# Causal attention with a value filter: the output tile ahead of the transposes, and one value tile of the next batch ahead of output tile 6

## The chip, the cores and the metric

The kernel runs on one core of a Trainium2 chip. The metric is the device time in microseconds of one execution. The core's engines run side by side and wait for each other by semaphores: TensorE (PE), VectorE (DVE), ScalarE (ACT), GpSimd (POOL), and SyncE (SP), which here issues every DMA. Each engine works through its own instructions in the order in which they are written.

## The reference

```python
B, S, D = (8, 1024, 512)
qkv = x @ W_qkv + b_qkv
q, k, v = jnp.split(qkv, 3, axis=-1)
scores = jnp.einsum('bid,bjd->bij', q, k) * (1.0 / np.sqrt(d))
scores = jnp.where(jnp.tril(jnp.ones((s, s), bool)), scores, -jnp.inf)
A = jax.nn.softmax(scores, axis=-1)
C = w0 * v_prev + w1 * v + w2 * v_next        # v shifted by one row down and up
out = jnp.einsum('bij,bjc->bic', A, C)
out = out - diagA[:, :, None] * (w2 * v_next)
x = _layernorm(x + out)
...
h = jax.nn.gelu(jnp.einsum('bsd,fd->bsf', x, _ternary(W1)) + b1, approximate=False)
x = _layernorm(x + jnp.einsum('bsf,df->bsd', h, _ternary(W2)) + b2)
```

## The kernel before

Two stages follow each other: attention with its layer norm, batch by batch (`attention`), and the MLP in chunks of 512 rows (`mlp`). The change touches the first only. Matmul operands are split into a high and a low part, and each product is the sum of three (high x high, high x low, low x high).

Seven of the eight batches are turns of a hardware loop (`batches`, line 324), the eighth is written out with `last=True`. A batch has eight row tiles `it` of 128 rows. Per tile the work is:

- PE: `v_tile(it + 3)`, twelve matmuls for a value tile; `scores(it)`; `transposes(it - 1)`, which turns the probabilities of the row before; `values(it - 2)`, output tile it-2, 3 matmuls for each of its it-1 blocks. Ahead of it = 0 and it = 4 stand four y tiles each (`y_half`), y(h, e), twelve matmuls each; they are what the scores are made from.
- ACT: `c_high` (high part of the filtered values), `probs_hi(it - 1)` (high part of the transposed row, L642), the exponential of row it (L611), `scale_diag(it - 1)` (L653), `normalize(it - 3)` (L659). It also makes the high part of y (L601) and, in `split_x`, of the next batch's x (L593).
- DVE: `v_out` (L764), `c_add` (L801), `row_max` (L792, L794), `row_scales(it - 1)` (L769 to L775), `probs_low(it - 1)` (L784), `c_low(it)` (L806), `shift_of(it - 3)` (L827), `residual(it - 2)` (L814 and the statistics behind it). It also makes the low part of y (`y_low`, L753) and of x (`split_x`, L747).
- POOL: `inv_std(it - 3)` (L713, L716), `taps_of(it + 1)` (L692 to L700), `rest(it - 1)` (L708), which waits for `scale_diag(it - 1)`.
- SP: the shifted copies of each value tile, the rows of x in and out, and the next batch's x.

Two PSUM banks (`main_ps`) take y tiles, value tiles and output tiles in turn. Their order is the list of `bank_order`: each name has a number, its parity the bank, and the product may start only when the DVE has taken what stood two numbers before (`main_free`, `main_taken`). Two more banks (`tr_ps`) take the transposes.

At the end of a loop batch PE runs values(6), transposes(7), the value tiles 0 to 2 of the next batch ("next"), values(7). A next value tile waits for `xT_ready`, that is for DVE's `split_x` of the quarter of x that it reads; quarter 0 holds tiles 0 and 1. On the DVE `split_x` of quarters 0 and 1 stands behind `row_scales(7)` and `shift_of(5)`; on ACT it stands behind `scale_diag(6)` and `normalize(4)`. `shift_of(5)` waits for POOL's `inv_std(5)`, which stands behind `rest(6)`.

Of the kernel before, what the change touches and what calls it, by code (L numbers as in the profile page):

```python
# [42 lines left out]
LEAD = 3  # L43
# [16 lines left out]
def bank_order(last):  # L60


    order = []
    for it in range(NT):
        if it % (NT // 2) == 0:
            order += [("y", it // (NT // 2), e) for e in range(KD)]
        if it + LEAD < NT:
            order.append(("v", it + LEAD))
        if it >= 2:
            order.append(("av", it - 2))  # L70
    order.append(("av", NT - 2))
    if not last:
        order += [("next", i) for i in range(LEAD)]
    return order + [("av", NT - 1)]


# [14 lines left out]
def tr_use(name):  # L91
    return TR_USE[name] % 2, TR_USE[name] // 2
# [17 lines left out]
def build(nc, x, xT, wqT, wkT, wv, bq, bv, taps, w1T, b1, w2T, b2, ident, causal, out):  # L110
# [136 lines left out]
    def attention(block):  # L247
# [206 lines left out]
        def _(pe):  # L454
# [43 lines left out]
            def scores(b, it, last):  # L498
                if it % (NT // 2) == 0:

                    for e in (KD - 2, KD - 1):
                        wait_taken(pe, b, ("y", it // (NT // 2), e), last)


                if it % 2 == 1:
                    pe.wait_ge(xT_ready, b * NXC + it * P // XC + 1)
                q = slice(it % (NT // 2) * P, (it % (NT // 2) + 1) * P)
                ps = score_ps[it % 2][:, score_at(it):]
                for a, z in score_spans(it):
                    mm = product(ps[:, a:z], [(y[:, e, q], r[:, e, a:z]) for e in range(KD) for y, r in (  # L510
                        (yT_hi, xT_hi), (yT_hi, xT_lo), (yT_lo, xT_hi))])
                mm.then_inc(score_full[it % 2], 1)

            def values(b, i, last):
                s = main_free(b, ("av", i), last)

                for g in range(i // 4 + 1):
                    t, k = tr_use((i, g))
                    pe.wait_ge(tr_taken[t], b * TR_PER + k + 1 + FREE)
                pe.wait_ge(c_ready, b * NT + i + 1 + FREE)  # L520
                product(main_ps[s], [(p[:, i % 2, j * P:(j + 1) * P], c[:, j, :]) for j in range(i + 1)
                                     for p, c in ((pT_hi, c_hi), (pT_hi, c_lo), (pT_lo, c_hi))]).then_inc(
                                         main_full[s], 1)

            def batch(b, last):
                for it in range(NT):
                    if it % (NT // 2) == 0:
                        y_half(b, it // (NT // 2), last)
                    if it + LEAD < NT:
                        v_tile(b, it + LEAD, ("v", it + LEAD), b, last)  # L530
                    scores(b, it, last)
                    if it >= 1:
                        transposes(b, it - 1)
                    if it >= 2:
                        values(b, it - 2, last)
                values(b, NT - 2, last)
                transposes(b, NT - 1)
                if last:


                    pe.wait_ge(ones_set, 1)
                    pe.wait_ge(abs_summed, 2 * SUMS)
                    pe.matmul(score_ps[0][:, 0:2 * SUMS], ones[:], abs_sum[:], start=True, stop=True).then_inc(
                        sum_full, 1)
                    first_chunk()
                else:
                    for i in range(LEAD):
                        v_tile(b + 1, i, ("next", i), b, last)
                values(b, NT - 1, last)

# [192 lines left out]
        def _(dve):  # L743
# [22 lines left out]
            def row_scales(b, i):  # L766

                dve.wait_ge(probs_ready, b * NT + i + 1)
                dve.reciprocal(inv_sum[:, i:i + 1], row_sum[:, i:i + 1]).then_inc(sum_inv, 1)  # L769
                dve.tensor_tensor_reduce(out=diag_junk[:], in0=probs[:, i % 2, i * P:(i + 1) * P],  # L770
                                         in1=identity[:], scale=1.0, scalar=0.0, op0=ALU.mult, op1=ALU.add,
                                         accum_out=diag[:, i:i + 1]).then_inc(diag_done, 1)
                dve.wait_ge(sum_inv, b * NT + i + 1)
                dve.wait_ge(diag_done, b * NT + i + 1)
                dve.tensor_scalar(neg_diag[:, i:i + 1], diag[:, i:i + 1], inv_sum[:, i:i + 1], -1.0, ALU.mult,  # L775
                                  ALU.mult).then_inc(coef_ready, 1)

            def probs_low(b, i):
                for g in range(i // 4 + 1):
                    s, _ = tr_use((i, g))  # L780
                    n = min(4 * g + 4, i + 1) - 4 * g
                    span = slice(4 * g * P, (4 * g + n) * P)
                    dve.wait_ge(thi_done, b * len(TR_USE) + TR_USE[i, g] + 1)
                    dve.tensor_tensor(pT_lo[:, i % 2, span], tr_ps[s][:, 0:n * P], pT_hi[:, i % 2, span],  # L784
                                      ALU.subtract).then_inc(tr_taken[s], 1)
# [18 lines left out]
            def c_low(b, i):  # L804
                dve.wait_ge(chi_done, b * NT + i + 1)
                dve.tensor_tensor(c_lo[:, i, :], c_sum[:, i % 2, :], c_hi[:, i, :], ALU.subtract).then_inc(  # L806
                    c_ready, 1)

            def residual(b, i, last):

                s, _ = main_use(("av", i), last)
                wait_full(dve, b, ("av", i), last)
                dve.wait_ge(rest_ready, b * NT + i + 1)
                dve.scalar_tensor_tensor(out=rows[:, i % 4, :], in0=main_ps[s], scalar=inv_sum[:, i:i + 1],  # L814
                                         in1=rows[:, i % 4, :], op0=ALU.mult, op1=ALU.add).then_inc(
                                             main_taken[s], 1)
                wait_taken(dve, b, ("av", i), last)
                dve.bn_stats(bn[:, i, :], rows[:, i % 4, :]).then_inc(bn_done, 1)

                dve.wait_ge(bn_done, b * NT + i + 1)  # L820
                dve.memset(wait_cell[:], 0.0)
                dve.bn_aggr(mean_var[:, i, :], bn[:, i, :]).then_inc(stats_ready, 1)
# [12 lines left out]
            def batch(b, last):  # L835
                for it in range(NT):
                    if it % (NT // 2) == 0:
                        for e in range(KD):
                            y_low(b, it // (NT // 2), e, last)
                    if it + LEAD < NT:  # L840
                        v_out(b, it + LEAD, ("v", it + LEAD), b, last)
                    c_add(b, it)
                    row_max(b, it)
                    if it >= 1:
                        row_scales(b, it - 1)
                        probs_low(b, it - 1)
                    c_low(b, it)
                    if it >= 3:
                        shift_of(b, it - 3)
                    if it >= 2:  # L850
                        residual(b, it - 2, last)
                row_scales(b, NT - 1)
                shift_of(b, NT - 3)
                if last:
                    residual(b, NT - 2, last)
                    probs_low(b, NT - 1)
                    thresholds()
                    ternary(dve, 0, 0)

                    for d in range(KD):  # L860
                        dve.wait_ge(t_hi_done, d + 1)
                        dve.tensor_tensor(x1T_lo[:, 0, d, :], first_ps[d], x1T_hi[:, 0, d, :],
                                          ALU.subtract).then_inc(x1T_ready[d % 2], 1)
                    ternary(dve, 0, 1)
                    residual(b, NT - 1, last)
                    ternary(dve, 0, 2)
                    ternary(dve, 1, 0)
                else:
                    for c in range(2):
                        split_x(b + 1, c)  # L870
                    residual(b, NT - 2, last)
                    probs_low(b, NT - 1)
                    for i in range(LEAD):
                        if i < 2:
                            split_x(b + 1, 2 + i)
                        v_out(b + 1, i, ("next", i), b, last)
                    residual(b, NT - 1, last)
                normalize(b, NT - 2)
                normalize(b, NT - 1)
# [303 lines left out]
```

## Time and profile before

| | |
|---|---|
| median of 3 runs | 1820.06 us (1815.94 to 1826.68) |
| the profiled execution, time | 1824.65 us |
| its span, first to last instruction | 1822.8 us |
| mean granted clock of PE | 0.990 |
| PE matmuls | 1779.2 us busy, 98% of the span |
| DVE / ACT / POOL | 1041.5 / 523.1 / 646.4 us busy |
| chain of work that ended last | PE 86%, POOL 5%, DVE 5%, DMA 2% |
| attention stage | to about 850 us of the span |

The chain is followed back from the last instruction: each step goes to what released it. PE's idle times are few, so each one shows as a row of its own. The granted clock is PE's, as a share of full speed.

### The profile page before, as it was taken

The page shows a single profiled execution, that of the slowest core. Times are in us where ns is not written, and L with a number is a line of the kernel's source. Part 1 is how long each engine was busy: PE and PEld are TensorE (multiplying, and loading weights), DVE is VectorE, ACT ScalarE, POOL GpSimd, SP SyncE. Part 2 cuts the span into 40 slices and gives each one's busy share as a digit, 9 for nine tenths or more (in the row PEclk, how much of TensorE's full clock was granted, in tenths as well). Part 3 has the DMA queues.
Part 4 walks back from the last instruction along what each step waited for, and adds up shares of the span by engine and source line. Part 5 has one row for each costly group of instructions (what it writes and reads, how often), then busy time and mean ns, then how long its engine had stood idle before and what let it go on. Part 6 is the DMA issues. An engine that isn't in the chain of part 4 may idle for free.

```text
span 1822.8 us, 23884 instructions
## 1 busy us (share of the span) xinstructions
PE 1779.2 (98%) x8258; PEld 1480.8 (81%) x8258; DVE 1041.5 (57%) x2064; ACT 523.1 (29%) x855; POOL 646.4 (35%) x647
## 2 busy tenths in 40 slices
PE   9999999999999999888999999999999999999998
PEld 6787888888888888776888888888888888888886
DVE  3666765665666766557955444544455445544554
ACT  2342424233332424353222222222222221222121
POOL 2648466574747584563012110211021102110220
PEclk9999999999999999998999999999999999999999
DMA  7224141424223241548010011001110111011101
GB/s 232 78 82 144 58 161 63 148 71 136 74 92 124 72 153 58 194 140 283 1 47 19 29 46 46 23 23 46 46 35 11 46 46 46 0 46 46 46 1 46
DMA packets 75134, 139.24 MB, mean 76 GB/s; under 512 B 11616, under 2 KB 13920, under 8 KB 74592
## 3 DMA queue, kind: packets, MB, share of 16 engines
q1 hardware_dynamic: 75104, 138.85, 22.8%
q8 instruction: 17, 0.28, 0.1%
q14 instruction: 13, 0.11, 0.0%
HBM read 71.71 MB, written 33.55 MB: 58 GB/s over the span
## 4 chain that ended last, share of the span: by engine, by line
PE 86%; POOL 5%; DVE 5%; DMA 2%; issue 1%; SPq 1%; ACT 0%; POOLq 0%; DVEq 0%
PE psum L458 32%; PE psum L997 25%; PE psum L1011 25%; PE psum L982 1%; PE psum L494 1%; POOL v_next L697 1%; POOL c_sum L692 1%; POOL v_prev L694 1%; POOL v_prev L700 1%; PE psum L568 1%; DVE c_sum L801 1%; DMA stage<-x_scratch 1%; DVE c_lo L806 1%; POOL rows L708 1%; DVE diag_junk L770 0%
## 5 line engine op out<-in xcount | busy, mean ns | idle before, releaser
L997 PE MATMUL psum<-x1T_hi,weights 128*128 128x512 f32 x1024 | 405.0, 396 | 0.9 <-issue 0.9
L1011 PE MATMUL psum<-w2t,hid_hi 128*128 128x512 f32 x1024 | 399.7, 390 | 4.0 <-DVE hid_lo L1097 4.0
L1011 PE MATMUL psum<-w2t,hid_lo 128*128 128x512 f32 x1024 | 399.6, 390 | 0.0
L997 PE MATMUL psum<-x1T_lo,weights 128*128 128x512 f32 x1024 | 399.5, 390 | 0.0
L1046 ACT ACTIVATE hid<-psum,b_col 128x512 f32<-128x512 f32 x256 | 176.6, 690 | 659.0 <-PE psum L997 654.4
L1095 DVE CAST hid_hi<-hid 128x512 fp32r<-128x512 f32 x256 | 121.7, 475 | 366.5 <-ACT hid L1046 366.5
L1064 POOL TENSOR_TENSOR stage<-stage,b_row 128x512 f32<-128x512 f32 x64 | 91.1, 1454 | 473.9 <-DVE x1T_lo L1090 473.9
L1011 PEld LDWEIGHTS psum<-w2t,hid_hi 128*128 128x128 f32 x1024 | 192.8, 188 | 45.2 <-issue 4.7
L1011 PEld LDWEIGHTS psum<-w2t,hid_lo 128*128 128x128 f32 x1024 | 192.8, 188 | 40.1
L997 PEld LDWEIGHTS psum<-x1T_hi,weights 128*128 128x128 f32 x1024 | 192.8, 188 | 39.7 <-issue 1.3
L997 PEld LDWEIGHTS psum<-x1T_lo,weights 128*128 128x128 f32 x1024 | 192.8, 188 | 38.4
L1097 DVE TENSOR_TENSOR hid_lo<-hid,hid_hi 128x512 fp32r<-128x512 f32 x256 | 191.9, 750 | 8.8
L458 PE MATMUL psum<-xT_hi,weights 128*128 128x512 f32 x512 | 168.8, 404 | 18.9 <-DVE rows L814 18.9
L458 PE MATMUL psum<-weights,xT_hi 128*128 128x512 f32 x512 | 168.6, 395 | 4.8 <-DVE yT_lo L753 4.8
L708 POOL TENSOR_TENSOR rows<-rows,v_next 128x512 f32<-128x512 f32 x64 | 87.8, 1372 | 173.8 <-ACT v_next L653 167.2
L1068 POOL TENSOR_TENSOR var_eps<-mean_var,pool_const 128x1 f32<-128x1 f32 x64 | 22.2, 346 | 340.2 <-DVE mean_var L1111 340.2
L458 PEld LDWEIGHTS psum<-xT_hi,weights 128*128 128x128 f32 x512 | 99.7, 195 | 44.1 <-DVE rows L814 22.3
L458 PE MATMUL psum<-xT_hi,yT_lo 128*128 128x512 f32 (+2 forms) x384 | 131.0, 341 | 0.0
L458 PE MATMUL psum<-xT_lo,yT_hi 128*128 128x512 f32 (+2 forms) x384 | 130.7, 340 | 0.0
L458 PE MATMUL psum<-xT_hi,yT_hi 128*128 128x512 f32 (+2 forms) x384 | 130.6, 340 | 0.0
L458 PEld LDWEIGHTS psum<-weights,xT_hi 128*128 128x128 f32 x512 | 96.9, 189 | 25.1 <-DVE yT_lo L753 5.2
L458 PE MATMUL psum<-c_hi,pT_hi 128*128 128x512 f32 x288 | 117.3, 407 | 0.0
(91 smaller groups left out, 2702.4 us busy)
## 6 DMA issues: line engine op xcount, KB each, us to landing
rows<-x_in SPq DMA_DIRECT2D x64, 256.0 KB, 2.9
x_scratch<-rows SPq DMA_DIRECT2D x64, 256.0 KB, 2.1
stage<-x_scratch SPq DMA_DIRECT2D x16, 1024.0 KB, 5.5
out<-stage SPq DMA_DIRECT2D x15, 1024.0 KB, 4.4
v_prev<-v SPq DMA_DIRECT2D x64, 224.0 KB, 2.6
v_next<-v SPq DMA_DIRECT2D x64, 224.0 KB, 2.5
stage<-xT_in SPq DMA_DIRECT2D x7, 2048.0 KB, 10.0
stage<-w1T_in SPq DMA_DIRECT2D x4, 1024.0 KB, 7.0
```

The lines of the kernel that those rows point to most:

```text
L458: mm = pe.matmul(dst, w, r, start=(n == 0), stop=(n == len(pairs) - 1))
L494: mm = pe.transpose(tr_ps[s][:, (j % 4) * P:(j % 4 + 1) * P], probs[:, i % 2, j * P:(j + 1) * P], identity[:])
L568: mm = pe.matmul(psum[:, e, :], wqT_raw[:, c, e * P:(e + 1) * P], wkT_raw[:, c, :], start=(c == 0), stop=(c == KD - 1))
L692: pool.tensor_tensor(c_sum[:, i % 2, :], v[:, i % 4, :], tap_row[:, 1, :], ALU.mult).then_inc(scaled_v, 1)
L708: pool.tensor_tensor(rows[:, i % 4, :], rows[:, i % 4, :], v_next[:, i % 4, :], ALU.add).then_inc(rest_ready, 1)
L997: mm = pe.matmul(main_ps[f % 2], w1t[:, d, f * P:(f + 1) * P], part[:, u, d, :], start=(d == 0 and part is x1T_hi), stop=(d == KD - 1 and ...
L1011: mm = pe.matmul(out_ps[t], part[:, f % 4, t * P:(t + 1) * P], w2t[:, f, :], start=(f == 0 and part is hid_hi), stop=(f == KF - 1 and part ...
L1046: act.activation(hid[:, f % 2, :], main_ps[f % 2], ACT.Gelu, bias=b1_col[:, f:f + 1]).then_inc(gelu_done[f % 2], 1)
L1064: pool.tensor_tensor(x1[:, u, t, :], x1[:, u, t, :], b2_row[:], ALU.add).then_inc(biased, 1)
L1068: pool.tensor_tensor(var_eps[:, t:t + 1], mean_var[:, t, 1:2], pool_const[:, 0:1], ALU.add).then_inc(var2_done, 1)
L1095: dve.tensor_copy(hid_hi[:, f % 4, :], hid[:, f % 2, :]).then_inc(hid_hi_done, 1)
L1097: dve.tensor_tensor(hid_lo[:, f % 4, :], hid[:, f % 2, :], hid_hi[:, f % 4, :], ALU.subtract).then_inc(hid_ready[f % 2], 1)
```

## The change

On PE, `values(it - 2)` goes ahead of `transposes(it - 1)` in every row tile. In loop batches, value tile 0 of the next batch goes ahead of values(6); tiles 1 and 2 stay ahead of values(7). `bank_order` gets the same place for ("next", 0). On DVE, `c_low(it)` and `residual(it - 2)` go ahead of `probs_low(it - 1)` and `shift_of(it - 3)`; at the end of a loop batch `v_out` of next tile 0 goes ahead of residual(6), and `split_x` of quarters 2 and 3 stands ahead of `v_out` of tiles 1 and 2. ACT's, POOL's and SP's instructions keep their order.

```diff
@@ bank_order
         if it >= 2:
             order.append(("av", it - 2))
+    if not last:
+        order.append(("next", 0))
     order.append(("av", NT - 2))
     if not last:
-        order += [("next", i) for i in range(LEAD)]
+        order += [("next", i) for i in range(1, LEAD)]
@@ PE, batch
                     scores(b, it, last)
+                    if it >= 2:
+                        values(b, it - 2, last)
                     if it >= 1:
                         transposes(b, it - 1)
-                    if it >= 2:
-                        values(b, it - 2, last)
+                if not last:
+                    v_tile(b + 1, 0, ("next", 0), b, last)
                 values(b, NT - 2, last)
                 transposes(b, NT - 1)
...
-                    for i in range(LEAD):
+                    for i in range(1, LEAD):
                         v_tile(b + 1, i, ("next", i), b, last)
                 values(b, NT - 1, last)
@@ DVE, batch
                         row_scales(b, it - 1)
+                    c_low(b, it)
+                    if it >= 2:
+                        residual(b, it - 2, last)
+                    if it >= 1:
                         probs_low(b, it - 1)
-                    c_low(b, it)
                     if it >= 3:
                         shift_of(b, it - 3)
-                    if it >= 2:
-                        residual(b, it - 2, last)
...
                         split_x(b + 1, c)
+                    v_out(b + 1, 0, ("next", 0), b, last)
                     residual(b, NT - 2, last)
                     probs_low(b, NT - 1)
-                    for i in range(LEAD):
-                        if i < 2:
-                            split_x(b + 1, 2 + i)
+                    for i in range(1, LEAD):
+                        split_x(b + 1, 1 + i)
                         v_out(b + 1, i, ("next", i), b, last)
```

The line numbers of the changed kernel are 2 higher on PE and 4 higher on DVE. PE at the end of a loop batch, before: the last matmuls of values(6), transposes(7) (x8), the wait for `xT_ready` (ISA), tile 0 of the next batch.

```order
L458 MATMUL psum<-c_hi,pT_hi 128x512
L458 MATMUL psum<-c_lo,pT_hi 128x512
L458 MATMUL psum<-c_hi,pT_lo 128x512
L494 MATMUL psum<-identity,probs 128x128 x8
L481 ISA
L458 MATMUL psum<-weights,xT_hi 128x512
L458 MATMUL psum<-weights,xT_lo 128x512
```

PE at the end of a loop batch, changed: the last matmuls of values(5), transposes(6) (x7), the same wait, tile 0.

```order
L460 MATMUL psum<-c_hi,pT_hi 128x512
L460 MATMUL psum<-c_lo,pT_hi 128x512
L460 MATMUL psum<-c_hi,pT_lo 128x512
L496 MATMUL psum<-identity,probs 128x128 x7
L466 REGISTER_ALU
L483 ISA
L460 MATMUL psum<-weights,xT_hi 128x512
L460 MATMUL psum<-weights,xT_lo 128x512
```

The wait and the tile have moved from behind transposes(7) to behind transposes(6), and values(6) with its 21 matmuls from ahead of them to behind.

DVE in row tile 7, before, from probs_low(6) on:

```order
L784 TENSOR_TENSOR pT_lo<-psum,pT_hi 128x512
L784 TENSOR_TENSOR pT_lo<-psum,pT_hi 128x384
L806 TENSOR_TENSOR c_lo<-c_sum,c_hi 128x512
L827 TENSOR_SCALAR shift_row<-mean_var,rstd 128x1
L814 SCALAR_TENSOR_TENSOR rows<-psum,inv_sum,rows 128x512
L818 BN_STATS bn<-rows 128x6
L821 MEMSET wait_cell 128x1
L822 BN_AGGR mean_var<-bn 128x2
```

The same eight instructions in the changed kernel:

```order
L810 TENSOR_TENSOR c_lo<-c_sum,c_hi 128x512
L818 SCALAR_TENSOR_TENSOR rows<-psum,inv_sum,rows 128x512
L822 BN_STATS bn<-rows 128x6
L825 MEMSET wait_cell 128x1
L826 BN_AGGR mean_var<-bn 128x2
L788 TENSOR_TENSOR pT_lo<-psum,pT_hi 128x512
L788 TENSOR_TENSOR pT_lo<-psum,pT_hi 128x384
L831 TENSOR_SCALAR shift_row<-mean_var,rstd 128x1
```

probs_low(6) and shift_of(4) now stand behind residual(5) and its statistics. Row tile 3, ahead of y_low(1,0), has the same move with residual(1), probs_low(2) and shift_of(0).

## Rows read from the trace of the kernel before

**Rows 1.** Waits of PE over the span: us in total, times, longest.

```profile
PE psum L458 <- DVE rows L814: 18.9, 8, 4.7
PE psum L458 <- DVE yT_lo L753: 4.8, 1, 4.8
...
PE psum L560 <- DMA stage<-x_scratch: 2.4, 1, 2.4
```

**Rows 2.** Timeline, PE, batch end: start, us, engine, line, op, out<-in, count, idle.

```profile
515.90 0.93 PE L494 MATMUL psum<-identity,probs 128*128 128x128 f32 x7
516.58 0.48 PE L458 MATMUL psum<-c_hi,pT_hi 128*128 128x512 f32 x1
...
525.54 1.03 PE L494 MATMUL psum<-identity,probs 128*128 128x128 f32 x8
526.33 0.48 PE L458 MATMUL psum<-weights,xT_hi 128*128 128x512 f32 x1
```

**Rows 3.** Timeline, DVE, the same batch end.

```profile
518.16 1.15 DVE L784 TENSOR_TENSOR pT_lo<-psum,pT_hi 128x512 fp32r<-128x512 f32 x2
519.23 0.68 DVE L806 TENSOR_TENSOR c_lo<-c_sum,c_hi 128x512 fp32r<-128x512 f32 x1
...
520.97 0.75 DVE L814 SCALAR_TENSOR_TENSOR rows<-psum,inv_sum,rows 128x512 f32<-128x512 f32 x1 [0.94 <-PE psum L458]
...
523.62 0.21 DVE L827 TENSOR_SCALAR shift_row<-mean_var,rstd 128x1 f32<-128x1 f32 x1 [0.38 <-POOL rstd L716]
523.86 2.36 DVE L747 TENSOR_TENSOR xT_lo<-stage,xT_hi 128x1024 fp32r<-128x1024 f32 x2
```

**Rows 4.** Timeline, ACT, the same batch end.

```profile
516.54 0.97 ACT L642 CAST pT_hi<-psum 128x512 fp32r<-128x512 f32 x2 [2.70 <-PE psum L494]
517.69 1.12 ACT L611 ACTIVATE probs<-psum,neg_max 128x1024 f32<-128x1024 f32 x1 [0.19 <-DVE neg_max L794]
...
518.80 0.71 ACT L653 ACTIVATE v_next<-v_next,neg_diag 128x512 f32<-128x512 f32 x1
...
520.79 1.98 ACT L593 CAST xT_hi<-stage 128x1024 fp32r<-128x1024 f32 x2
```

**Rows 5.** Timeline, POOL, row tiles 6 and 7 of that batch.

```profile
512.59 0.64 POOL L713 TENSOR_TENSOR var_eps<-mean_var,pool_const 128x1 f32<-128x1 f32 x1
513.30 0.55 POOL L716 TENSOR_TENSOR rstd<-var_eps,pool_const 128x1 f32<-128x1 f32 x1
519.59 1.47 POOL L708 TENSOR_TENSOR rows<-rows,v_next 128x512 f32<-128x512 f32 x1 [5.74 <-ACT v_next L653]
```

**Rows 6.** Stretches behind waits: us, PE busy (matmuls), granted clock, DMA share, GB/s.

```profile
69.82:72.55 2.73, 2.73 (x7) 0.50 0.01 3
...
476.99:479.72 2.73, 2.73 (x12) 1.00 0.00 0
...
755.55:759.92 4.37, 4.37 (x13) 0.63 0.00 0
```

**Rows 7.** Timeline, PE, y(1,1) in the middle of that batch.

```profile
476.99 0.50 PE L458 MATMUL psum<-xT_hi,weights 128*128 128x512 f32 x1 [1.84 <-DVE rows L814]
```

**Rows 8.** Timeline, DVE, around residual(1).

```profile
474.70 0.55 DVE L784 TENSOR_TENSOR pT_lo<-psum,pT_hi 128x384 fp32r<-128x384 f32 x1
475.17 0.98 DVE L806 TENSOR_TENSOR c_lo<-c_sum,c_hi 128x512 fp32r<-128x512 f32 x1
...
476.20 0.73 DVE L814 SCALAR_TENSOR_TENSOR rows<-psum,inv_sum,rows 128x512 f32<-128x512 f32 x1
...
477.80 0.75 DVE L753 SCALAR_TENSOR_TENSOR yT_lo<-psum,u_col,yT_hi 128x512 fp32r<-128x512 f32 x1
```

**Rows 9.** Timeline, ACT, normalize(0) and y(1,0).

```profile
476.31 0.81 ACT L659 ACTIVATE rows<-rows,shift_row,rstd 128x512 f32<-128x512 f32 x1 [0.71 <-DVE shift_row L827]
477.03 0.67 ACT L601 ACTIVATE yT_hi<-psum,u_col 128x512 fp32r<-128x512 f32 x1
```

**Rows 10.** Timeline, POOL, beside c_low(3).

```profile
474.27 1.34 POOL L694 TENSOR_TENSOR v_prev<-v_prev,tap_row 128x512 f32<-128x512 f32 x1
```

## The prediction

> **What bounds the kernel now.** I first read who TensorE (PE) waited for [rows 1]. In the attention stage it never stops but for a handful of waits, so every microsecond by which they grow or shrink moves the end. The largest are eight waits, one a batch, for line 814: the DVE's output tile i-2 (`residual`). The second row is the wait of the first MLP transposes for their data, which can hide a delay of the last batch.
>
> All times below are those of the fifth batch unless another is named; all seven loop batches run the same code. At its end PE runs scores(7), transposes(6), values(5), values(6), transposes(7) and the three value tiles of the next batch without a pause [rows 2]. From there: transposes(6) take 516.58 - 515.90 = 0.68 us; the 39 matmuls of values(5) and values(6) take 525.54 - 516.58 = 8.96 us, 0.23 each, so 4.13 for the 18 of values(5) and 4.82 for the 21 of values(6); transposes(7) take 0.79. The first value tile of the next batch starts at 526.33, and what it needs, the low half of the next x (`xT_lo`, L747), was started at 523.86 and its first quarter done about 1.2 us later, at 525.1 [rows 3]. So its slack is only about 1.2 us. That is the number on which the case turns.
>
> **The end of a loop batch.** PE now runs scores(7), values(5), transposes(6), tile 0 of the next batch, values(6). Tile 0 stands 4.82 + 0.79 = 5.6 us earlier in its queue than before: scores(7) end at 515.90, values(5) at 520.03, transposes(6) at 520.71. What the tile waits for does not come earlier. It comes later:
> - ACT copies the transposed row 6 before it takes the exponential of row 7. The copy starts 0.64 us after the transposes begin and takes 0.97 [rows 2, 4]; it moves by the 4.13 of values(5) to 520.67 and ends at 521.64. The exponential, ready for its input since 517.69, starts then, and `scale_diag(6)` follows 518.80 - 517.69 = 1.11 later, at 522.7, ending 0.71 later, at 523.4.
> - POOL's `rest(6)` waits for `scale_diag(6)` and takes 1.3 to 1.5 [rows 5]; with 1.4 it ends at 524.8. Behind it in POOL's queue is `inv_std(5)`, 0.64 + 0.08 + 0.55 = 1.27 when it follows at once [rows 5]: 526.1. Its input is there long before: DVE's residual(5) starts 0.26 behind values(5), as it did (520.97 against 520.71), so at 520.3, and its chain lasts 1.6 (worked out below, in the middle of a batch).
> - DVE: `probs_low(6)` follows that chain at 521.9 and lasts 1.1; `shift_of(4)` and `row_scales(7)` are through by 523.8. Then `shift_of(5)` waits for POOL until 526.1, and split_x(next, 0) is queued right behind it: from its start to the split's is 523.86 - 523.62 = 0.24 [rows 3], so 526.35, plus 1.2 for the quarter, 527.55.
> - ACT's own half of the split is not last: `normalize(4)` at 523.3, split 0.72 later (as `normalize(0)` below), done at 525.0 by 0.99 a quarter [rows 4].
>
> So tile 0 starts at about 527.6, and PE idles 527.6 - 520.7 = **6.9 us**. Everything behind it is then covered: values(6) has its inputs since 523; `v_out` 0 is done some 4 us before tile 1 needs the bank; split 2 now stands behind probs_low(7), so `v_out` 1 ends about 1.4 us before values(7) wants its bank. SP's shifts of tile 0 start about 2 us later than before by the clock on the wall, but earlier against values(7), behind which alone POOL takes them up, so the next batch starts in the same relation of engines, 6.9 us late. Seven times: **48.3**. Bounds of the stall: without POOL's part, ACT's split at 525.0 and 1.2 of DVE give 5.6; with the slowest `rest` and 0.5 of further waiting, 7.5. I take 6.9, since each step of it has a row.
>
> **The clock behind it.** The stretches behind the waits for line 814 [rows 6]: in the first batch the granted clock was 0.50 and only 7 matmuls started in the time of twelve; in the fifth it was 1.00. Of the seven loop batches four read under 1.00 (the first is shown) and three 1.00 (the first of them is shown). Behind the last batch's 4.8 us for `yT_lo` [rows 1] a tile of twelve took 4.37 instead of 2.73, which is 1.64 lost. 0.50 is the lower of the two levels, 1.2 GHz. A stall of 6.9 should cost that 1.6 each time: 7 x 1.6 = **11.2**; between 0 and 12.
>
> **The middle of a batch** (y(1,1) waits for residual(1)) [rows 7 to 10]. DVE now runs c_low(3), residual(1), probs_low(2), shift_of(0). Two removed predecessors, 0.47 + 0.13 = 0.60, would bring residual(1) to 475.60. But c_low would start at 474.70 beside POOL's L694, which holds until 475.61. In the trace c_low took 0.98 there and ended 0.54 after POOL's instruction, while with POOL idle it took 0.68 [rows 3, 8, 10]. If it waits for POOL it still ends at 476.15, and residual(1) moves from 476.20 to 476.07: 0.13. The Trainium skill, "SBUF — State Buffer", section "SBUF: two separate sides", calls the port pair of VectorE and GpSimd an exclusive lock, held for a whole instruction once the vector instruction has two SBUF inputs. By that rule the gain here is 0.13, and by a mere slowdown it would be nearer 0.60.
>
> What comes next is worse. DVE's chain of residual(1) is 477.80 - 476.20 = 1.60; from 476.07 probs_low(2) starts at 477.67 and shift_of(0) ends at 478.34. ACT's `normalize(0)` waits for it, and ahead of the high half of y(1,0) it takes 0.72; that half ends 0.67 later and DVE's low half 0.75 later [rows 8, 9], at 480.6. Its bank is what y(1,2) needs, and PE wants that at 476.86 + 2.73 = 479.6. So a new wait of 1.0 us stands behind one that is 0.13 shorter: +0.9 where the clock was full, -0.1 in the four batches whose y(1,1) ran slowly and hid it: **+2.2** in seven batches. Bounds: -4.2 (0.60 seven times) and +8 (three more clock drops on top).
>
> **Elsewhere in the loop** the old order has room: for i = 4 to 6 the delayed transposes finish 4 to 5 us of scores ahead of the values that need them, against about 2.6 us of copies and subtraction. I count nothing.
>
> **The last batch** has no next tile; values(6) comes right behind transposes(6) and waits for probs_low(6), now behind residual(5): by the steps above 521.9 + 1.1 = 523.0 against 520.7, 2.4 us with the hand-over, and up to 1.6 of clock. The first MLP transposes waited 2.4 us for their data [rows 1], which absorbs part unless the load too is late (it is issued behind ACT's sums, which move back as well). Between 1.6 and 4.0; with 0.4 for its middle I take **2.2**.
>
> **Sum.** 48.3 + 11.2 + 2.2 + 2.2 = 64 us slower. The profiled execution took 1824.65 us (span 1822.8), 0.25% above the median of the runs, 1820.06; so about 1888.6 for such an execution and 1884 as a median.
>
> **Rivals.**
> 1. Faster than before. Place: the start of the next batch's tile 0. If the split of x were done when transposes(6) end, nothing would wait there, and residual(i-2) ahead of probs_low would shorten eight waits by 0.60 and spare the four slow clocks of 1.6: 1820 - 4.8 - 6.4 = 1809. It decides from the point at which the chain from scores(7) to the first quarter of `xT_lo` is shorter than 4.8 us. Before it took 525.1 - 515.9 = 9.2, so it would have to halve although it has become longer. Chance 0.03.
> 2. The stall comes, the clock's price does not, or only in part: 1820 + 48 + 4 = 1873. Against it: in four of seven loop batches far shorter waits already had it low. Chance 0.10.
> 3. The stall is ACT's alone: POOL's inv_std(5) is not last. 7 x (5.6 + 1.6) + 4 gives 1874. Against it: its queue has `rest(6)` ahead. Chance 0.10.
> 4. A second wait behind the stall, of about 2 us a batch (values(7) for probs_low(7) or `v_out` 1, whose slack I put at 1.4, or POOL late for the next batch): 1884 + 14 = 1898. Chance 0.10.
> 5. The change does little: DVE's early instructions are as late as they were, and the stall at tile 0 is below 1 us, because ACT takes the exponential as soon as its maximum is there: within 9 us of 1820. The order of ACT's queue speaks against it. Chance 0.02.
> The forecast itself has 0.65.
>
> The Trainium skill, "TensorE: Matmul & The Clock Gate", section "HAM oscillation — how this bites in real kernels", warns that idle gaps which recur in a loop make its clock fall in every turn; by that the price of 11.2 is paid in full and rival 2 falls. No trace of before shows so long a wait inside the loop.
>
> **Range and chances.** From rivals 2 and 3 with some of the shorter stall, 1866, to rival 4, 1898. Faster or slower by less than 0.5% (9 us, what a measurement of this kernel tells from no change) is same: faster 0.03, same 0.02, slower 0.95.
>
> **What would show it.** Each loop batch has one new idle time of PE of 6 to 8 us, ahead of a `psum<-weights,xT_hi` matmul and put down to DVE `xT_lo`; PEclk dips once there; DVE idles 2 us for POOL's rstd just before its split; ACT's exponential of row 7 starts right behind its copy. The wait for `rows` in the middle is hardly shorter, and one of about 1 us for `yT_lo` stands 2.7 us behind it. The MLP stage is unchanged. The prediction is wrong if tile 0 waits less than 4 us, or if the batches between these two places have grown.

## The result and the profile after

| | before | changed |
|---|---|---|
| median | 1820.17 us (4 runs) | 1891.36 us (1888.77 to 1891.51, 4 runs) |
| span of the profiled execution | 1822.8 us | 1889.7 us |
| mean granted clock of PE | 0.990 | 0.977 |

The changed kernel takes 1.0372 times as long, 95% interval 1.0347 to 1.0396. Its median is 71 us higher, against 64 forecast. The ratios here and below are estimates from all runs of both kernels, so they differ a little from the quotient of two medians: 3.72% of 1820 is 68 us.

The waits of PE in the changed kernel, over the span (us in total, times, longest), which answer to [rows 1]:

```profile
PE psum L460 <- DVE xT_lo L751: 42.7, 7, 6.3
PE psum L460 <- DVE rows L818: 14.9, 8, 4.5
PE psum L460 <- DVE yT_lo L757: 9.4, 7, 5.0
...
PE psum L460 <- DVE pT_lo L788: 2.8, 2, 2.3
PE psum L564 <- DVE pT_lo L788: 2.0, 1, 2.0
```

Seven waits for `xT_lo` are new, one in each loop batch. The waits for rows lost 4.0 us in eight, those for `yT_lo` gained 4.6, and the last batch waits for `pT_lo` (2.3) ahead of values(6). Together 71.8 us, where the same places had 18.9 + 4.8 + 2.4 = 26.1 before: +45.7. The MLP stage is unchanged: from its first matmul to the end of the span it takes 973.0 us in both.

One of the seven, in the timeline of PE (start, us, what, idle before), answering to [rows 2]:

```profile
554.86 0.92 PE L496 MATMUL psum<-identity,probs 128*128 128x128 f32 x7
561.85 0.79 PE L460 MATMUL psum<-weights,xT_hi 128*128 128x512 f32 x1 [6.07 <-DVE xT_lo L751]
...
566.74 0.39 PE L460 MATMUL psum<-c_hi,pT_hi 128*128 128x512 f32 x1
```

Transposes(6), then 6.07 us of nothing, then the next batch's tile 0. Its twelve matmuls last until 566.74, 4.89 us instead of 2.73.

What ACT did meanwhile, answering to [rows 4]:

```profile
555.49 0.97 ACT L646 CAST pT_hi<-psum 128x512 fp32r<-128x512 f32 x2 [6.51 <-PE psum L496]
556.35 1.13 ACT L615 ACTIVATE probs<-psum,neg_max 128x1024 f32<-128x1024 f32 x1
...
557.45 0.73 ACT L657 ACTIVATE v_next<-v_next,neg_diag 128x512 f32<-128x512 f32 x1
558.06 0.82 ACT L663 ACTIVATE rows<-rows,shift_row,rstd 128x512 f32<-128x512 f32 x1
558.77 1.99 ACT L597 CAST xT_hi<-stage 128x1024 fp32r<-128x1024 f32 x2
```

And POOL, answering to [rows 5]:

```profile
558.25 1.27 POOL L712 TENSOR_TENSOR rows<-rows,v_next 128x512 f32<-128x512 f32 x1 [8.13 <-ACT v_next L657]
559.47 0.20 POOL L717 TENSOR_TENSOR var_eps<-mean_var,pool_const 128x1 f32<-128x1 f32 x1
559.75 0.55 POOL L720 TENSOR_TENSOR rstd<-var_eps,pool_const 128x1 f32<-128x1 f32 x1
```

And the DVE, answering to [rows 3]:

```profile
555.06 0.75 DVE L818 SCALAR_TENSOR_TENSOR rows<-psum,inv_sum,rows 128x512 f32<-128x512 f32 x1 [1.34 <-PE psum L460]
...
560.33 0.21 DVE L831 TENSOR_SCALAR shift_row<-mean_var,rstd 128x1 f32<-128x1 f32 x1 [1.83 <-POOL rstd L720]
560.57 2.36 DVE L751 TENSOR_TENSOR xT_lo<-stage,xT_hi 128x1024 fp32r<-128x1024 f32 x2
```

ACT idles 6.51 us for the transposes, with its exponential queued behind the copy. It then runs copy, exponential, `scale_diag` without a break. POOL starts as that ends. The DVE idles 1.83 for POOL's rstd and only then splits x. This is the chain that was forecast, link for link; the steps on POOL were shorter.

The granted clock behind the seven waits, four of them shown (stretch, PE busy and matmuls begun, clock, DMA share, GB/s), answering to [rows 6]:

```profile
125.64:129.64 4.00, 4.00 (x10) 0.53 0.00 0
234.60:238.60 4.00, 4.00 (x9) 0.50 0.00 0
...
561.85:566.24 4.39, 4.39 (x10) 0.50 0.00 0
...
780.42:784.73 4.31, 4.31 (x10) 0.50 0.00 0
```

The seven add up to 29.7 us of PE work at the lower of its two levels, 1.2 GHz, which costs half of that, 14.8 us. After these waits the low clock stays on for 3.7 to 4.4 us of PE's work, against the 3.4 us or less behind the waits of before.

### The profile page after: what moved, and what is told of

The parts are those of the page before. It is cut to its first block, busy times and chain, and to the rows that moved or that the text cites. A ratio compares the mean times of both kernels' runs of the same rounds, so it can differ in the third digit from the quotient of the medians.

```text
span 1889.7 us, 23870 instructions
## 1 busy us (share of the span) xinstructions
PE 1800.0 (95%) x8258; PEld 1490.1 (79%) x8258; DVE 1063.3 (56%) x2064; ACT 515.4 (27%) x855; POOL 642.5 (34%) x647
## 4 chain that ended last, share of the span: by engine, by line
PE 85%; DVE 8%; issue 3%; POOL 2%; ACT 2%; DMA 1%; SPq 0%; DVEq 0%; POOLq 0%; ACTq 0%
PE psum L460 32%; PE psum L1002 24%; PE psum L1016 24%; PE psum L987 1%; DVE c_sum L805 1%; PE psum L496 1%; PE psum L572 1%; DVE diag_junk L774 1%; DVE rows L818 1%; DVE bn L822 1%; DVE neg_max L798 1%; POOL rows L712 1%; DVE xT_lo L751 0%; DVE v L768 0%; ACT probs L615 0%
## 5 line engine op out<-in xcount | busy, mean ns | idle before, releaser
L460 PE MATMUL psum<-weights,xT_hi 128*128 128x512 f32 x512 | 183.9, 425 | 47.8 <-DVE xT_lo L751 42.7
L460 PEld LDWEIGHTS psum<-weights,xT_hi 128*128 128x128 f32 x512 | 105.0, 205 | 72.3 <-DVE xT_lo L751 44.4
```

The costliest lines, as they stand in the source:

```text
L460: mm = pe.matmul(dst, w, r, start=(n == 0), stop=(n == len(pairs) - 1))
```

## The experiments

Each was timed beside runs of the kernel before on the same chip: a median of 1818.61 us (7 runs) for the first four, of 1823.30 (12 runs) on another chip for the other four. So differences below are taken against the runs beside each version.

**The swap alone.** The changed kernel with all three next tiles back behind transposes(7) (below), and with `bank_order` and the DVE's end of a loop batch as before.

```diff
-                if not last:
-                    v_tile(b + 1, 0, ("next", 0), b, last)
                 values(b, NT - 2, last)
...
-                    for i in range(1, LEAD):
+                    for i in range(LEAD):
                         v_tile(b + 1, i, ("next", i), b, last)
...
```

> One part of the change alone: output tile i-2 ahead of the transposes (PE) and c_low, residual ahead of probs_low (DVE); all three value tiles of the next batch stay behind transposes(7), as before. Theory (each part costs by itself; the swap delays what hangs on transposes(6)): values(6) now follows transposes(6) at once and waits about 2.3 us for DVE's probs_low(6) in each of the eight batches, as it did once in the changed kernel's last batch (2.27), plus some 1.7 us of low clock each; the waits for rows in the middle fall from 1.84 to 1.44 and a new one of 0.74 for yT_lo stands behind them. Sum 7 x (2.3 + 1.7 + 0.3) + 4 = 34: about 1854 us. No wait for xT_lo. Rival (only the early tile costs, the swap is free or helps): 1815 to 1820 us and no wait for pT_lo in the loop.

Measured: 1853.41 us, 1.0177 times before (1.0147 to 1.0208), 35 us more. Waits of PE:

```profile
PE psum L458 <- DVE pT_lo L784: 19.1, 10, 2.3
PE psum L458 <- DVE rows L814: 15.6, 8, 4.5
PE psum L458 <- DVE yT_lo L753: 10.1, 8, 5.6
```

No wait for `xT_lo`, and eight of 2.25 to 2.28 us for probs_low(6). So the swap costs by itself: output tile 5 ahead of transposes(6) leaves output tile 6 with nothing between it and the transposes that it needs. The rival is out. That the time came within 1 us of the 1854 expected is in part luck. The clock was low behind four of the seven loop waits for `pT_lo`, not all, and of the four low clocks that before had in the middle one was left; On the other side it had not counted that 18 more waits than before stand in the attention stage, at some 0.26 us each for PE's restart (see the last section).

**The tile alone.** PE's row tiles (below) and DVE's in the old order, next tile 0 ahead of values(6).

```diff
-                    if it >= 2:
-                        values(b, it - 2, last)
                     if it >= 1:
                         transposes(b, it - 1)
+                    if it >= 2:
+                        values(b, it - 2, last)
...
```

> The other part alone: value tile 0 of the next batch ahead of values(6); the order of transposes, values, probs_low and residual as before. Theory: the tile is wanted at 520.7 on the clock of the fifth batch before and its input is ready at 525.1, so seven waits of 4.4 us for xT_lo and about 1.8 of low clock behind each, 7 x 6.2 = 43: about 1863 us. The rows wait in the middle stays at 1.5 to 2.3. By that the two parts together are worth more (34 + 43) than the change (71), because the stall at the tile hides the wait for pT_lo. Rival (the stall of 6.07 us is all due to the tile's place, the swap has no part in it): seven waits of 6.1, about 1875 us.

Measured: 1868.46 us, 1.0260 times before (1.0229 to 1.0290), 50 us more. Waits of PE:

```profile
PE psum L460 <- DVE xT_lo L751: 29.7, 7, 4.5
PE psum L460 <- DVE rows L818: 17.8, 8, 4.4
```

4.2 us a wait in six batches, where 4.4 was worked out from the trace of before; the rival, 6.1 in each, is out. The swap adds 1.9 to each (6.07 against 4.21). 35 and 50 make 85, but the two together cost 71. In the changed kernel tile 0 and its wait stand between transposes(6) and values(6), and the waits of 2.3 us for `pT_lo` are absent from all seven loop batches. That these account for the whole difference is worked out, not tested.

**POOL out of the chain.** The changed kernel with `shift_of(5)` behind two quarters of split_x.

```diff
                 row_scales(b, NT - 1)
-                shift_of(b, NT - 3)
                 if last:
+                    shift_of(b, NT - 3)
...
                     for c in range(2):
                         split_x(b + 1, c)
+                    shift_of(b, NT - 3)
                     v_out(b + 1, 0, ("next", 0), b, last)
```

> The changed kernel with one instruction moved: at the end of a loop batch DVE's shift_of(5), which waits for POOL's rstd, stands behind the two quarters of split_x instead of ahead of them. Theory (the chain to the tile runs through ACT's exponential, scale_diag and POOL): with POOL out, ACT's own quarter is last. In the changed kernel it ends about 559.8 and DVE's starts at 560.57, so the wait of 6.07 falls by about 0.8 to 5.3 in seven batches: 1891 - 6 = 1885 us, and DVE's split follows ACT's. Rival (POOL's instructions end just in time and are not what the tile waits for): 6.07 stays and the time with it, 1891 us.

Measured: 1888.50 us, 1.0380 times before (1.0345 to 1.0414). The time cannot be told from the changed kernel's by these runs; the profiles differ. The wait of PE over the span:

```profile
PE psum L460 <- DVE xT_lo L751: 37.4, 7, 5.3
```

The DVE's row of the split in the fifth batch:

```profile
554.29 2.36 DVE L751 TENSOR_TENSOR xT_lo<-stage,xT_hi 128x1024 fp32r<-128x1024 f32 x2 [1.34 <-ACT xT_hi L597]
```

The wait is 5.34 in every loop batch, 5.3 us less in all, and the split's releaser is now ACT. POOL was last, as its rstd held the split back by 0.73 beyond the end of ACT's own quarter. About half of the gain went into the clock: the work at the low clock behind the seven waits adds up to 35.4 us against 29.7, which is 2.9 us more lost. That leaves 2.4 us, less than the runs of one kernel lie apart.

The stretches of low clock around the fifth batch's wait show how (us, PE busy and matmuls begun, clock, DMA share, GB/s; first the idle part, then the part behind PE's restart). The changed kernel:

```profile
559.40:561.85 2.45, 0.00 (x0) 0.51 0.29 107
561.85:566.40 4.55, 4.55 (x11) 0.51 0.00 0
```

This run:

```profile
554.40:555.57 1.17, 0.00 (x1) 0.52 0.42 159
555.57:561.40 5.83, 5.83 (x14) 0.51 0.00 0
```

Both stretches are 7.0 us long. With the shorter wait PE restarts earlier in it, so more of it falls on work.

**The split as soon as scores(7) are done.** The changed kernel; on ACT the exponential and split_x 0 ahead of probs_hi(6), on DVE split_x 0 ahead of residual(5), at the end of loop batches.

```diff
@@ ACT, batch
+                    early = not last and it == NT - 1
                     c_high(b, it)
-                    if it >= 1:
+                    if it >= 1 and not early:
                         probs_hi(b, it - 1)
...
                                    accum_out=row_sum[:, it:it + 1]).then_inc(probs_ready, 1)
+                    if early:
+                        split_x(b + 1, 0)
+                        probs_hi(b, it - 1)
...
-                    for c in range(2):
-                        split_x(b + 1, c)
+                    split_x(b + 1, 1)
@@ DVE, batch
                     c_low(b, it)
+                    if not last and it == NT - 1:
+                        split_x(b + 1, 0)
                     if it >= 2:
                         residual(b, it - 2, last)
...
```

> The changed kernel, but at the end of a loop batch the first quarter of the next x is split as soon as scores(7) are done: on ACT the exponential of row 7, then split_x 0, then probs_hi(6); on DVE split_x 0 behind c_low(7), ahead of residual(5). Theory (the tile waits for a late split and for nothing else): the quarter is ready about 0.3 to 0.5 us after transposes(6) end; seven waits under 1 us in place of 6.07, no low clock there; probs_low(6) at about the tile's end, so no new wait over 0.5. With the middle as in the changed kernel and 5 us for the last batch: about 1826 us. Rival (something else stands behind the split, such as the bank, or probs_low(6) for values(6) takes over): 2 us or more a batch stay, 1850 us or above.

Measured: 1834.55 us, 1.0076 times before (1.0047 to 1.0106). Waits of PE:

```profile
PE psum L460 <- DVE rows L821: 15.3, 8, 4.0
PE psum L460 <- DVE yT_lo L760: 10.8, 9, 5.5
...
PE psum L460 <- DVE xT_lo L754: 1.7, 7, 0.2
```

The seven waits fall from 42.7 to 1.7 us, and of the 71 us over before 16 are left. No low clock stands behind these waits. The stall was the late split and nothing behind it. The kernel is 9 us slower than expected and still slower than before. With this stall gone the swap's other waits remain, in the middle and in the last batch: all waits of the attention stage sum to 33 us against 26 before, in 28 places instead of 10. Why the expectation was 9 us too low is not taken apart further.

**Residual first, c_low behind.** The kernel before, PE untouched; DVE in row tiles 2 and 3 only.

```diff
                     if it >= 1:
                         row_scales(b, it - 1)
+                    if it in (2, 3):
+                        if it == 3:
+                            shift_of(b, 0)
+                        residual(b, it - 2, last)
+                        probs_low(b, it - 1)
+                        c_low(b, it)
+                        continue
+                    if it >= 1:
                         probs_low(b, it - 1)
                     c_low(b, it)
```

> The kernel before, PE's order untouched. Only on DVE, in row tiles 2 and 3: row_scales, shift_of(0), residual(it-2), probs_low(it-1), c_low(it); before, probs_low, c_low and shift_of stood ahead of residual. Theory (c_low ran beside a POOL instruction and could not end before it, so it is c_low that keeps residual(1) back): residual(1) starts about 474.85 instead of 476.20 on the clock of the fifth batch before, the waits for rows fall from 1.5 - 2.3 to about 0.4, and c_low, now behind, may hold y_low(1,0) so that y(1,2) waits up to 0.7. Gain 7 x 0.8 to 1.3 and four low clocks of 1.7: 1818 - 14 = about 1804 us. Rival (residual waits for its own inputs, rest(1) or the output tile, and the order ahead of it does not matter): 1818 us, waits as before.

Measured: 1810.80 us, 0.9940 times before (0.9924 to 0.9957). Waits of PE:

```profile
PE psum L458 <- DVE rows L814: 8.6, 8, 2.8
PE psum L458 <- DVE yT_lo L753: 5.7, 1, 5.7
```

The waits for rows fell from 18.9 to 8.6 us, and the clock was full behind every one of them. The DVE's rows of the fifth batch show why:

```profile
468.16 0.74 DVE L814 SCALAR_TENSOR_TENSOR rows<-psum,inv_sum,rows 128x512 f32<-128x512 f32 x1
...
470.24 0.68 DVE L806 TENSOR_TENSOR c_lo<-c_sum,c_hi 128x512 fp32r<-128x512 f32 x1
```

residual(1) starts behind the row scales at once, and c_low, later now, begins as POOL's instruction is over (it ended at 470.19) and takes 0.68 instead of 0.98. The gain is 12.5 us between the medians and 11 by the ratio, where 14 were expected; five of the seven loop waits are now 0.3 to 0.8 us, the first two 1.6. The wait that might have stood ahead of y(1,2) did not come. The rival, waits as before, is out.

**Residual ahead of row_scales too.**

```diff
+                    if it in (2, 3):
+                        if it == 3:
+                            shift_of(b, 0)
+                        residual(b, it - 2, last)
+                        row_scales(b, it - 1)
+                        probs_low(b, it - 1)
+                        c_low(b, it)
+                        continue
                     if it >= 1:
                         row_scales(b, it - 1)
```

> As the run with residual ahead of probs_low and c_low in row tiles 2 and 3, but residual (and shift_of(0)) ahead of row_scales too. Theory: residual(1) starts at about 473.4, y(1,1) no longer waits, but row_scales(2), and with it ACT's scale_diag(2), normalize(0) and the high half of y(1,0), come 1.3 later: a wait of about 1.4 for yT_lo ahead of y(1,2). Total wait in the middle 1.4, against 1.84 before: about 1812 us, worse than the version with row_scales first. Rival (only the wait for rows matters): 1804 us or below.

Measured: 1816.36 us, 0.9965 times before (0.9951 to 0.9979). Waits of PE:

```profile
PE psum L458 <- DVE yT_lo L753: 17.0, 9, 4.6
...
PE psum L458 <- DVE rows L814: 1.7, 1, 1.7
```

The wait for rows is gone from the loop and a wait for `yT_lo` of 1.0 to 1.8 has taken its place. The rival, that only the wait for rows matters, is out: the median is 6 us above that of the version with row_scales first. Ahead of the new wait ACT's `scale_diag(2)` waits for the row scales, as ACT's timeline of the fifth batch shows:

```profile
472.91 0.72 ACT L653 ACTIVATE v_next<-v_next,neg_diag 128x512 f32<-128x512 f32 x1 [2.02 <-DVE neg_diag L775]
```

**c_low(3) behind y_low(1,0).** As the run with residual first, but y_low(1,0), which y(1,2) waits for, has c_low no longer ahead of it.

```diff
                         for e in range(KD):
                             y_low(b, it // (NT // 2), e, last)
+                            if it and e == 0:
+                                c_low(b, 3)
...
                         probs_low(b, it - 1)
-                        c_low(b, it)
+                        if it == 2:
+                            c_low(b, it)
```

> As the run with residual ahead of probs_low and c_low in row tiles 2 and 3, but c_low(3) stands behind y_low(1,0), whose low half y(1,2) waits for. Theory: the wait for rows is again about 0.4 and none for yT_lo is left in the loop; low clocks in the middle gone: 1818 - 7 x 1.4 - 6.8 = about 1801 us. Rival (c_low, now later, keeps POOL's taps(5) or values(3) waiting, so the wait moves): another wait of 1 us in row tiles 4 to 6 and 1808 us or more.

Measured: 1807.54 us, 0.9925 times before (0.9908 to 0.9942), the lowest median of all versions. It is 0.75% below the kernel before, and by the two ratios (0.9925 / 1.0372) 4.3% below the changed one. Waits of PE:

```profile
PE psum L458 <- DVE rows L814: 7.1, 8, 2.8
```

The gain is 15.8 us between the medians and 14 by the ratio, where 17 were expected. No other wait of 0.2 us or more is left in the loop, so the later c_low costs nothing there. Whether it beats the version with c_low ahead (1810.80) is not settled: the intervals overlap.

**shift_of(0) ahead of c_low(3), in the changed kernel.**

```diff
+                    if it == 3:
+                        shift_of(b, 0)
                     c_low(b, it)
...
-                    if it >= 3:
+                    if it >= 4:
                         shift_of(b, it - 3)
```

> The changed kernel with shift_of(0) ahead of c_low(3) in row tile 3. Theory: the wait of 0.74 for yT_lo came from ACT's normalize(0), which waited for shift_of(0) and stood ahead of the high half of y(1,0); it goes, while the wait for rows stays at 1.44, since c_low ends with POOL's instruction in any case: seven times 0.74 less, 1891 - 5 = 1886 us. Rival (c_low runs at its own pace and is only slowed): the wait for rows grows by the 0.13 of shift_of.

Measured: 1885.27 us, 1.0352 times before (1.0332 to 1.0373). Waits of PE:

```profile
PE psum L460 <- DVE rows L818: 14.6, 8, 3.8
PE psum L460 <- DVE yT_lo L757: 6.2, 1, 6.2
```

The six waits of 0.7 for `yT_lo` in the loop are gone; what is left is the last batch's. The waits for rows did not grow by shift_of's 0.13, as they should have if c_low ran at its own pace: in the fifth batch it is 1.38. c_low started later and still ended 0.54 behind POOL's instruction, 1.33 us long instead of 1.45:

```profile
503.86 1.33 DVE L810 TENSOR_TENSOR c_lo<-c_sum,c_hi 128x512 fp32r<-128x512 f32 x1
```

POOL's instruction beside it:

```profile
503.31 1.34 POOL L698 TENSOR_TENSOR v_prev<-v_prev,tap_row 128x512 f32<-128x512 f32 x1
```

## Why the prediction was right, and where it missed

- **The place and the chain of the stall: right.** Seven waits ahead of tile 0, released by the split behind POOL's rstd. The two parts done alone, POOL taken out of the chain, and the split made early each moved the wait as the chain says (4.2, 5.3 and 0.24 for 6.07).
- **Its size: 6.9 forecast, 6.07 measured** (42.7 us in seven instead of 48.3). The term that was too large is POOL's: `rest(6)` took 1.27 and `inv_std(5)` 0.20 + 0.08 + 0.55 = 0.83 instead of 1.27. The 0.64 in [rows 5] was misread as the price of an instruction that follows at once. The DVE held it up, with an addition of two SBUF inputs that ended at 513.18; POOL's instruction started at 512.59 and ended at 513.23:

```profile
512.28 0.90 DVE L801 TENSOR_TENSOR c_sum<-c_sum,v_prev 128x512 f32<-128x512 f32 x1
```

  At the stall the DVE idles, so there was nothing to wait for and 0.20 came. These steps make 0.6. Another 0.24 is how the profile counts: its idle time starts at the modelled end of the transposes (554.86 + 0.92), the forecast's 0.68 behind their start.
- **The clock: 1.6 a stall forecast, 2.1 measured** (14.8 instead of 11.2 us). The price was read behind a wait of 4.8 us. The clock fell at all seven, so rival 2 is out. In this the trace agrees with what the Trainium skill, "TensorE: Matmul & The Clock Gate", section "HAM oscillation — how this bites in real kernels", says of idle gaps that recur in a loop. Rival 3 is out by the run with POOL out of the chain (5.34 instead of 6.07), rival 4 since no new wait stands between tile 0 and the middle of the next batch.
- **The middle: +2.2 forecast, -2.6 in the traces.** The lock held: c_low started at 508.57, beside a POOL instruction that ended at 509.48, and ended at 510.02, 0.54 later, as in [rows 8, 10]. The DVE's rows of the changed kernel:

```profile
508.57 1.45 DVE L810 TENSOR_TENSOR c_lo<-c_sum,c_hi 128x512 fp32r<-128x512 f32 x1
509.94 0.74 DVE L818 SCALAR_TENSOR_TENSOR rows<-psum,inv_sum,rows 128x512 f32<-128x512 f32 x1
```

  And POOL's beside them:

```profile
508.13 1.35 POOL L698 TENSOR_TENSOR v_prev<-v_prev,tap_row 128x512 f32<-128x512 f32 x1
```

  y(1,1) came 4.46 us behind y(1,0) (starts 506.28 and 510.74), before 4.72 (472.27 and 476.99): 0.26 earlier, where 0.13 was forecast. The rest of that gain is POOL's: its instruction ended 3.20 behind the start of y(1,0), before 3.34. The new wait for `yT_lo` came in six loop batches, 0.70 to 0.74. What was missed is the clock: it was low behind one of these waits, not four, so 4.9 us that stood in the middle of before went away. With 0.7 more of idle time in seven batches and 1.6 for six more restarts of PE (0.26 each, see the last section), the middle became 2.6 us faster instead of 2.2 slower, by one execution of each kernel.
- **Elsewhere in the loop: right.** No wait in row tiles 4 to 7; only the first batch has one of 0.49 for `pT_lo`, in row tile 3.
- **The last batch: 2.2 forecast, about 4 measured.** Its values(6) waited 2.27, as worked out. But the MLP transposes still waited 2.0 instead of 2.4, now for `pT_lo` (L564), so only 0.4 was absorbed; and the clock was low behind three waits instead of two.
- **Not in the forecast:** at 23.6 us the changed kernel ran 6.8 us at a low clock, the kernel before did not. The stretch in the changed kernel (columns as above):

```profile
23.60:30.40 6.80, 6.80 (x22) 0.50 0.32 115
```

  The same stretch before:

```profile
23.60:30.40 6.80, 6.80 (x31) 1.00 0.29 98
```

  That is 3.4 us in a place that the change does not touch. The tile alone and the two versions with residual ahead of probs_low and of row_scales have it as well; the two closest to the changed kernel (shift_of(5) behind the split, shift_of(0) ahead of c_low) have not. So nothing ties it to the change; its cause is open.

The sum, on the spans (66.9 us): waits 45.7; clock behind tile 0 14.8, at the start 3.4, in the middle -4.9, in the last batch 2.2; fifteen more waits at 0.26 each for their restart, 3.9. That makes 65.1; 1.8 stays open. The total of the forecast is therefore better than its terms: a stall 5.6 us too large and a middle 4.8 too large stand against a clock 3.6 too small, a last batch 2.1 too small and the 3.4 at the start. That 64 came so near to the measured time is in part luck.

## What to carry to other kernels

An instruction that is moved ahead fills a gap only if its input is ready there: before, PE ran tile 0 with 1.2 us to spare, so 5.6 us earlier it should wait 4.4, and by itself it waited 4.2. Look for the last link of the chain to that input in the queue of each engine that it crosses, for here one reordering of PE delayed a copy on ACT, which delayed an exponential, a scaling, two POOL instructions and a split. Where the DVE is held in an instruction by one of POOL's, put what is waited for ahead of that instruction: that move, in two row tiles on the DVE and none on PE, made the kernel 0.6 to 0.75% faster.

## What the runs showed of the hardware that was not expected

**A wait costs about 0.26 us more than its idle time reads.** The timeline of PE around y(1,1) in the changed kernel:

```profile
508.91 0.39 PE L460 MATMUL psum<-xT_hi,weights 128*128 128x512 f32 x1
510.74 0.50 PE L460 MATMUL psum<-xT_hi,weights 128*128 128x512 f32 x1 [1.44 <-DVE rows L818]
511.08 0.39 PE L460 MATMUL psum<-xT_lo,weights 128*128 128x512 f32 x1
```

Without a wait the second row would start 0.23 behind the first, at 509.14; it starts 1.60 later. The third stands 0.34 behind the second instead of 0.23. Together 1.71, where the idle time says 1.44, since it is counted from the modelled end of a matmul, 0.39 behind its start. This is one wait at full clock; at others the share can differ, so the 3.9 us in the sum above is an estimate.

**A shorter wait can cost more in clock.** With waits of 5.34 us the clock stayed low for 3.0 to 5.9 us after the restart, with 6.07 to 6.32 for 3.7 to 4.4. In the fifth batch the whole low stretch was 7.0 us in both kernels; what differed was how much of it PE spent idle, 1.17 or 2.45 us. So the loss depends on where in the low stretch PE restarts, and not on the length of the wait alone. What sets the start of the stretch was not tried.

**VectorE and GpSimd take turns.** Whenever `c_low` (128x512, two SBUF inputs) met an instruction of POOL's that was already running, it ended 0.54 to 0.57 us after it: 31 times in the attention stage of before, 37 times in the changed kernel, as from 475.17 to 476.15 in [rows 8, 10] and from 508.57 to 510.02 above. It works the other way round too: POOL's small `inv_std` instruction (L713) that met one of the DVE's with two SBUF inputs ended about 0.05 us after that, as at 513.23 above. This is what the Trainium skill, "SBUF — State Buffer", section "SBUF: two separate sides", calls an exclusive lock of the shared ports. The output tile's addition, with one input in PSUM, took 0.74 beside POOL and 0.74 to 0.75 without it.
